# Own strip's second 1x1 convolution moved behind the value tiles, and the key-norm product moved ahead of two inverse tiles

## What was changed

TensorE: `k_norms` is issued before `inverse` 2 instead of behind it, and `c2` 0 and 1 (lag 1) go from before `low` to behind the last `values`. ScalarE: `left_scores` comes before `inverse` 2, and the four `values` copies before `c2` 0, 1 and `conv_gelu` 1. The ring's order follows. VectorE: the second `low_minus_high` comes ahead of `make_probs`.

```diff
 RING = [...
         ("t", 0), ("t", 1), ("t", 2), ("t", 3), ("idct", 0), ("idct", 1), ("idct", 2), ("idct", 3),
-        ("c2", 0), ("c2", 1), ("v", 0), ("v", 1), ("v", 2), ("v", 3)]
+        ("v", 0), ("v", 1), ("v", 2), ("v", 3), ("c2", 0), ("c2", 1)]
@@ ScalarE, period
                     inverse(n, 1)
+                    left_scores(n)
                     inverse(n, 2)
-                    left_scores(n)
                     inverse(n, 3)
                     exponent(n)
+                    for j in range(4):
+                        values(n, j)
                     c2(n, 0, 1)
                     c2(n, 1, 1)
                     conv_gelu(n, 1)
-                    for j in range(4):
-                        values(n, j)
@@ VectorE, period
                     if low:
                         low_minus_high(n, 0)
+                        low_minus_high(n, 1)
                     if attn:
                         make_probs(n)
                     if low:
-                        for q in range(1, 4):
-                            low_minus_high(n, q)
+                        low_minus_high(n, 2)
+                        low_minus_high(n, 3)
@@ TensorE, period
                     score(n, 3)
+                    k_norms(n)
                     inverse(n, 2)
-                    k_norms(n)
                     inverse(n, 3)
-                    c2(n, 0, 1)
-                    c2(n, 1, 1)
                     low(n, 0)
                     values(n, 0)
                     low(n, 1)
                     values(n, 1)
+                    c2(n, 0, 1)
+                    c2(n, 1, 1)
```

## The program it belongs to

```python
x_dct = DCT_2d(groupnorm(x))                     # b c h w
# attention over channels, per 8x8 block and head (4 heads of 16)
q, k, v = x_tri @ Wq, x_tri @ Wk, x_tri @ Wv     # x_tri: the 64 positions of a block x 64 channels
attn = softmax((l2norm(q) @ l2norm(k).T) * rescale)
x_low = (attn @ v) @ proj_w + proj_b
# convolutions
h1 = gelu(conv1x1(x_dct, c1a)); h1 = gelu(depthwise3x3(h1, c1b))
x_conv = h1 + x_dct
x_high = gelu(conv1x1(x_conv, c2)) + x_conv
x_out = coef * x_low + (1 - coef) * x_high + x_dct
return x + IDCT_2d(x_out)
```

## The kernel as it stood

| | |
|---|---|
| profiled execution | 4172.93 us, span 4171.1 us |
| granted TensorE clock, mean of the span | 0.917 |
| TensorE matmul (PE) busy | 3597.1 us, 86% |
| VectorE (DVE) busy | 2816.4 us, 68% |
| ScalarE (ACT) busy | 2181.2 us, 52% |
| GpSimd (POOL) busy | 1691.1 us, 41% |
| 2000 to 2300 us of the span: PE / DVE / ACT / POOL busy | 266.04 / 213.59 / 194.40 / 163.67 us |
| 2000 to 2300 us: granted TensorE clock | 0.91 |

### Profiler output for the unedited kernel

One profiled execution on the slowest core, in us unless ns is written; L12 is line 12 of the kernel. 1 busy time (PEld: TensorE's weight loads), 2 busy tenths in 40 slices (PEclk: granted clock), 3 DMA queues, 4 the chain that ended last, 5 costly groups with the idle time before them and its releaser, 6 DMA issues. The chain is left out here.

```text
span 4171.1 us, 120304 instructions
## 1 busy us (share of the span) xinstructions
PE 3597.1 (86%) x53552; PEld 2235.2 (54%) x53552; DVE 2816.4 (68%) x3190; ACT 2181.2 (52%) x3470; POOL 1691.1 (41%) x1157
## 2 busy tenths in 40 slices
PE   4889868888888988888888888888888888689998
PEld 2444435565666656666666556665666556433333
DVE  6676427777777677766777676777777677456666
ACT  0111125666666666666666666666666666422232
POOL 1000003555555555555555555555555555500000
PEclk9999977899998999989998998999998989799999
DMA  7787332222222222222222222222222222199999
GB/s 274 252 308 256 147 92 50 48 58 58 58 58 59 58 58 63 54 58 51 64 56 62 58 58 58 60 58 58 64 56 55 64 52 58 32 369 404 404 404 362
DMA packets 764316, 512.58 MB, mean 123 GB/s; under 512 B 612144, under 2 KB 614320, under 8 KB 761776
## 3 DMA queue, kind: packets, MB, share of 16 engines
q1 hardware_dynamic: 711600, 370.89, 30.1%
q0 software_dynamic: 17408, 67.11, 4.7%
q10 hardware_dynamic: 34816, 67.12, 4.2%
HBM read 303.19 MB, written 201.85 MB: 121 GB/s over the span
## 5 line engine op out<-in xcount | busy, mean ns | idle before, releaser
L693 DVE SCALAR_TENSOR_TENSOR psum<-m_h,m_tap_w,psum 128x1024 f32<-128x1024 f32 x1024 | 1320.4, 1289 | 33.7
L492 POOL TENSOR_TENSOR m_hi<-m_hi,m_xc 128x1024 f32<-128x1024 f32 x128 | 373.3, 2916 | 651.4 <-ACT m_hi L545 651.4
L498 POOL TENSOR_TENSOR m_sq<-m_qk 128x512 f32<-128x512 f32 x256 | 266.6, 1041 | 666.0 <-ACT m_qk L575 666.0
L1054 PE MATMUL psum<-i_z_sb,i_idct_h 128*128 128x512 f32 x1024 | 456.7, 600 | 57.1 <-DMA i_z_sb<-z_dram 57.0
L267 PE MATMUL psum<-f_x_sb,f_dct_s 128*128 128x512 f32 x1024 | 451.8, 605 | 0.0
L575 ACT ACTIVATE m_qk<-psum 128x512 f32<-128x512 f32 x512 | 307.3, 600 | 182.5 <-PE psum L829 182.5
L808 PEld LDWEIGHTS psum<-m_dct_w,m_y_st 128*128 128x128 f32 x2560 | 296.7, 195 | 153.0 <-issue 153.0
L808 PE MATMUL psum<-m_dct_w,m_y_st 128*128 128x128 f32 x2560 | 307.0, 280 | 80.3 <-ACT m_v L545 49.3
L829 PEld LDWEIGHTS psum<-m_wqk,m_xd 64*128 64x128 f32 x4096 | 262.4, 195 | 201.3 <-ACT m_qk L575 144.8
L929 PE MATMUL psum<-m_xd,m_wts 64*64 64x512 f32 x1024 | 190.9, 814 | 200.4 <-ACT m_hi L545 196.8
L1054 PEld LDWEIGHTS psum<-i_z_sb,i_idct_h 128*128 128x128 f32 x1024 | 190.3, 190 | 323.4 <-issue 321.7
(11 more groups left out here) (83 smaller groups left out, 5596.1 us busy)
## 6 DMA issues: line engine op xcount, KB each, us to landing
m_y_st<-y_dram SPq DMA_DIRECT2D x256, 320.0 KB, 4.7
f_x_sb<-x POOLq DMA_DIRECT2D x64, 1024.0 KB, 9.2
y_dram<-f_y_sb SPq DMA_DIRECT2D x128, 512.0 KB, 5.0
z_dram<-m_out SPq DMA_DIRECT2D x256, 256.0 KB, 4.0
i_z_sb<-z_dram SPq DMA_DIRECT2D x256, 256.0 KB, 10.6
i_x_sb<-x SPq DMA_DIRECT2D x128, 512.0 KB, 12.5
result<-i_o_sb ACTq DMA_DIRECT2D x128, 512.0 KB, 7.6
m_coef<-coef SPq DMA_DIRECT2D x32, 512.0 KB, 6.5
```

The lines of the kernel that those rows point to most:

```text
L492: nc.gpsimd.tensor_tensor(part, part, xc[:, rows], ALU.add).then_inc(u_done, 1)
L693: nc.vector.scalar_tensor_tensor(out=conv_acc, in0=rows, scalar=tap_w[:, t:t + 1], in1=conv_acc, op0=ALU.mult, op1=ALU.add).then_inc(tap_s ...
L1054: last = nc.tensor.matmul(psum[:, 2 * (n % 4) + q, :], idct_h[:, k, m * P:(m + 1) * P], z_sb[:, slot, k, q, :], start=(k == 0), stop=(k == 1))
```

## On the chip

The kernel needs nearly the same time, 0.41% more.

The changed kernel takes 4188.11 us (median of 20 runs), the kernel before 4170.66 us in the same rounds: a ratio of 1.0041, 95% interval [1.0028, 1.0055]. It is slower by 17.45 us, or 17.45 / 64 = 0.27 us a period.

The account below looks back on a forecast made before the run. The prediction took a loop through TensorE and ScalarE as the bound; spectrum 1 some 0.9 us later, less about 0.6 us caught up, gave net +0.3 us a period, times 64 about +16 us: 4190 us, range 4110 to 4245.

Parts of the forecast that it names:

- a loop through TensorE and ScalarE: Mixing phase: a period of about 45 us is bound by a loop through these two engines.
- a stop of 3.16 us before the value tiles: TensorE at the period's end: waits 3.16 us for banks before the first value tiles; the change removes this.
- Softmax forward by at most 1.35 us: ScalarE: earlier key norms bring the softmax forward by no more than its 1.35 us wait for the logits.
- c2 ends 6.4 us after the exponent begins: ScalarE: behind four value copies and the table load, c2 ends about 6.4 us after the exponent begins, where it was 3.0.
- `add_p` shrinks from 3.51 to about 2.35 us: GpSimd: moved off the softmax's last product, add_p shrinks to about its neighbour's 2.35 us, giving back 1.15 us.
- `spectrum` 1 some 0.9 us later: ScalarE, next period: spectrum 1 waits for GpSimd's add_p and add_x behind the late c2, so starts some 0.9 us later.
- 0.6 us is caught up: ScalarE and TensorE: with the first dct almost 2 us sooner and more dct tiles ready, they catch up about 0.6 us.
- net +0.3 us a period: Whole period: net +0.3 us, times 64, about +16 us.
- The other side: GpSimd's chain has room in most periods: dct's 1.9 us earlier start gives 120 us, 4054 us; chance of over 0.5% faster 0.28.

## Looking back

### Why the prediction was right, point by point

**Main cause.** The change is two changes that nearly cancel. Bringing the softmax forward (key norms and `left_scores` ahead of one inverse tile), alone in the kernel before, took 85 us off (4084.41 against 4169.35 us). Moving c2 behind the value tiles, alone, cost 101 us (4270.67 us). Together that is +16 us; the change measured +17 us (4188.11 against 4170.66 us). The c2 half loses in good part because two additions on GpSimd, `add_p` and behind it `add_x`, hang on c2, and ScalarE's `spectrum` 1 of the next period, which empties a bank that TensorE's last dct tile needs, hangs on `add_x`: in the changed kernel ScalarE's wait for `add_x` is 144.3 us over 43 periods, 3.36 us in each, where it was 12.0 us in all. The test is GpSimd's `add_p` cut to 32 of 256 columns in both kernels, which leaves out most of that sum: the changed one took 4041.39 us and the one before 4140.6, so with that chain shortened the change gains 99 us, and with the chain whole it loses 17. In periods of the profiled runs with the same time (3 to 4 us) at the lower TensorE clock of 1.2 GHz, the cut took 1.61 us off the changed kernel's period and 0.02 us off the other's, so the difference is not the clock's alone. How much of the 101 us went this way is not shown, since the c2 half alone was not run with the cut.

**What bounds.** The prediction took a loop through TensorE and ScalarE as the bound, with a stop of 3.16 us before the value tiles. For the kernel before the runs bear it out: the softmax alone shortened that stop from 3.16 to 1.82 us and gained 1.33 us a period. In the changed kernel the stop is gone, but others came: 0.56, 1.27 and, through GpSimd, 1.96 us, in all 3.79 us where 3.16 and 0.78 us had been 3.94. The c2 half alone, which removes the 3.16 us too, is 2.4% slower, so taking the stop away gains nothing by itself where such stops take its place.

**Softmax forward by at most 1.35 us, ScalarE's wait for the logits.** Right: that wait is gone from the changed kernel, and alone this half gave 85 / 64 = 1.33 us a period.

**c2 ends 6.4 us after the exponent begins, instead of 3.0.** The prediction's own terms (3.3 + 0.6 + 1.28 + 1.1) add up to 6.28. Measured 6.12: two pairs of value copies, a wait of 1.04 us between them for TensorE, a table load of 1.28 us, and c2. The load is the same 1.28 us in either order; only what stands before it changed. The Trainium skill, page "ScalarE: Activation LUTs", section "What ACT_TABLE_LOAD costs", gives about 1283 ns for a load and 1380 ns more for a drain. The trace agrees on the load (1283 ns in all 42 loads ahead of c2 between 1000 and 3000 us of the kernel before) and shows no such drain here: the load starts 0.02 us after the operation before it ends, and the next operation 0.01 us after the load.

**`add_p` shrinks from 3.51 to about 2.35 us.** Measured 2.37. Beside VectorE's last softmax product it is long, away from it short. VectorE's timeline of the kernel before has that product from 2075.61 to 2077.90; `add_p` started at 2076.62, 1.28 us before its end, and took 1.16 us longer than its neighbour of 2.35 us. With the softmax alone moved forward, `add_p` started 2.17 us before the product's end and took 4.40 us, 2.04 us longer than its neighbour of 2.36. The rows of the product before, and of both with the softmax alone moved forward:

```profile
2075.61 2.29 DVE L741 TENSOR_TENSOR m_probs<-m_logits,m_side_inv 128x2048 f32<-128x2048 f32 x1
...
2070.55 2.29 DVE L741 TENSOR_TENSOR m_probs<-m_logits,m_side_inv 128x2048 f32<-128x2048 f32 x1
2070.67 4.40 POOL L492 TENSOR_TENSOR m_hi<-m_hi,m_xc 128x1024 f32<-128x1024 f32 x1 [8.59 <-ACT m_hi L545]
```

So GpSimd's addition grew by nearly the whole overlap, 1.16 of 1.28 us and 2.04 of 2.17 us. The Trainium skill, page "SBUF — State Buffer", section "Who interferes with whom", says that a VectorE instruction with two SBUF inputs contends with a GpSimd instruction that reads SBUF; both pairs of rows agree.

**`spectrum` 1 some 0.9 us later, of which 0.6 us is caught up, net +0.3 us a period.** From the exponent it came 10.90 us later where it was 8.95, so +1.95, and less the 1.35 us it is +0.6. The delay was put 0.3 us too large, mostly because c2 ended at 6.12 and not at 6.4 us. The net is 17.45 / 64 = +0.27 us, so 0.33 us was caught up and not 0.6; in periods with like time at 1.2 GHz the net is +0.49 to +0.57 us and hardly anything was caught up. The mechanism is as forecast, but that the sum came out within 2 us is luck: two errors of about 0.3 us cancelled, and at like clock the order costs more than the 0.27 us.

**The other side: if GpSimd has room, the first dct's start 1.9 us sooner counts in full.** The start did come sooner, 5.77 us after the exponent where it was 6.45, so 0.68 us, and with the exponent's 1.35 us 2.03 in all. GpSimd had no room for it to count. With `add_p` cut the change is worth 99 us, not 120, and 1.10 us a period at like clock (3 to 4 us at 1.2 GHz); the softmax alone, without the cut, had given 85 us, and 1.34 us a period at like clock. Whether c2's later place gains anything once GpSimd has room is therefore open: the softmax alone was not run with the cut.

**What the prediction did not see** is that the chain has a second end. With `add_x` put ahead of `add_p` in the changed kernel, `spectrum` 1 waited 1.4 us less, but the blends, GpSimd's work behind the two, ran into the next period's squares (TensorE's waits for squares rose from 17.7 to 54.4 us over some 42 periods). The granted clock of the profiled run fell from 0.916 to 0.899, and the kernel took 0.83% longer than the kernel before, where it had been 0.41%. In periods with 3 to 4 us at 1.2 GHz the swap gained 0.65 us, so its loss went with the clock; what lowered the clock stays open.

### What to carry to other kernels

Before moving a producer behind the work it blocks, follow its own readers into the next period: here a stop of 3.16 us on TensorE was bought off with a wait of 3.36 us that GpSimd handed to ScalarE. Split a change into its halves when they touch different chains: the half that gained 85 us was hidden under one that lost 101. And compare orders at like granted clock, period by period: the cut of `add_p` took 26 us off the kernel before, though its periods with like time at 1.2 GHz did not change.

### What the runs showed that was not expected

The granted clock is not the same for every order of the same work. The mean time at 1.2 GHz per period went from 5.65 us (softmax alone) to 11.09 us (`add_x` first in the changed kernel), and the eight compared executions of that last kernel alone spread from 4172 us at 0.917 to 4228 us at 0.899. Windows of its profiled run show it changing from one half millisecond to the next (the column before the last two is the clock):

```profile
1000.00:1500.00 500.00, 451.87 (x8222) 308.50 (x8215) 347.02 (x342) 310.44 (x515) 250.96 (x174) 0.87 0.25 58
1500.00:2000.00 500.00, 447.91 (x8663) 301.93 (x8662) 357.58 (x352) 322.58 (x536) 263.21 (x184) 0.91 0.24 56
2000.00:2500.00 500.00, 451.28 (x8146) 308.32 (x8147) 343.51 (x340) 307.85 (x510) 246.86 (x171) 0.86 0.25 58
2500.00:3000.00 500.00, 447.27 (x8815) 300.77 (x8813) 364.90 (x360) 327.84 (x545) 267.27 (x187) 0.94 0.26 60
```

TensorE is busy for nearly the same 447 to 452 us in each, with 8% more instructions done at 0.94 than at 0.86. What makes one stretch be granted less than another stays open.
